# Adjacency tiles fetched during the norms, semaphores cleared by ranges, and typed features from split 16-bit products weighted by two engines

### What is the reference?

```python
def _L0_gnn_ref(h, adj, W1, W2, b):      # h 4096x128, W1 128x16, W2 16x128x128
    node = h @ W1
    hw = jnp.einsum('nc,kcf->nkf', h, W2)
    x = jnp.einsum('nk,nkf->nf', node, hw)
    x = adj @ x
    x = x + node @ b
    return jax.nn.relu(x)
...
x = x + _L0_gnn_ref(_layernorm(x), adj, ...)   # then L0_ffn: top-2 of 8 experts
x = x + _L1_gnn_ref(_layernorm(x), adj, ...)   # softmax over neighbours; then L1_ffn: heads
x = x + _L2_gnn_ref(_layernorm(x), adj, ...)   # softmax over neighbours; then L2_ffn: 6 experts
x = x + _L3_gnn_ref(_layernorm(x), adj, ...)   # normalised adjacency product; then L3_ffn
```

### Which lines change?

Three things change. The four buffers and the landing semaphores of an adjacency stream are allocated at the head of the graph layer, and the first four fetches are issued by the norm stage behind its weight loads; the stages only refill. Semaphores are cleared by ranges of consecutive numbers, one instruction a range. In the typed features `xT` and the type matrices are split into a high and a low 16-bit part, and each product is three 16-bit products into one bank; six banks form a ring. Each tile has four banks: VectorE weights two of them, ScalarE the other two (eight instructions of 128 columns each), VectorE adds the halves (1024 columns), GpSimd adds eight blocks to four (512 columns) and four to two (256 columns), and VectorE adds the last two (128 columns). `node` is now the transpose of `nodeT` and the loops are unrolled. The removed lines of the typed features stand in the listing above; the same edits of the calls in the layers `l1`, `l2` and `l3` are left out.

```diff
--- before.py
+++ after.py
@@ -59,13 +59,24 @@
     def begin_layer(self):
         self.layer, self.sems = ExitStack(), []
 
+    def runs(self):
+        left, found = sorted(s.num for s in self.sems), []
+        while left:
+            n = 1
+            while n < len(left) and left[n] == left[0] + n:
+                n += 1
+            found.append(range(left[0], left[0] + n))
+            left = left[n:]
+        return found
     def end_layer(self):
 
         with self.nc.Block() as block:
             @block.gpsimd
             def _(pool):
-                for s in self.sems:
-                    pool.sem_clear(s)
+                for run in self.runs():
+                    pool.sem_clear(run)
         self.layer.close()
 
 
@@ -99,7 +110,36 @@
             sp.wait_ge(stored, 16)
 
 
-def norm_stage(core, loads, tag, proj=None):
+class TileStream:
+    DEPTH = 4
+    def __init__(self, core, own, src, tag):
+        self.src = src
+        self.buf = own.enter_context(core.nc.sbuf_tensor(tag + "_tiles", [P, self.DEPTH, N], FP32))
+        self.landed = [core.sem(f"{tag}landed{i}") for i in range(self.DEPTH)]
+    def start(self, sp):
+        for q in range(self.DEPTH):
+            sp.dma_start(self.buf[:, q:q + 1, :], self.src[:, q:q + 1, :]).then_inc(self.landed[q], 16)
+    def refill(self, sp, it, q):
+        return sp.dma_start(self.buf[:, q:q + 1, :], self.src[:, ds(it * self.DEPTH + q, 1), :]).then_inc(
+            self.landed[q], 16)
+def adj_columns(adjT):
+    return adjT.rearrange("t p j i -> p t (j i)")
+def adj_rows(adj):
+    return adj.rearrange("(t p) j -> p t j", p=P)
+def norm_stage(core, loads, tag, proj=None, ahead=None):
 
 
 
@@ -123,6 +163,8 @@
             def _(sp):
                 for dst, src in loads:
                     sp.dma_start(dst, src).then_inc(loaded, 16)
+                if ahead is not None:
+                    ahead.start(sp)
                 if loads:
                     sp.wait_ge(loaded, 16 * len(loads))
 
@@ -568,117 +610,210 @@
     K = NODE_K
     KB = GW // D
     NB = K // KB
+    HALF_K, HB = K // 2, NB // 2
+    RING, BUFS = 6, 3
     with ExitStack() as own:
...
+        def sb(name, shape, dt=FP32):
+            return own.enter_context(nc.sbuf_tensor(f"{tag}_{name}", shape, dt))
+        xs, w2s = sb("xs", [P, 2, N], FP16), sb("w2s", [P, 2, K * D], FP16)
+        nodeT, node = sb("nodeT", [K, 2, GW]), sb("node", [P, T, K])
+        byvec = core.xn[:, 0:BUFS * HALF_K, :].rearrange("p (b k) d -> p b k d", k=HALF_K)
+        four = core.xn[:, BUFS * HALF_K:T, :].rearrange("p (b k) d -> p b k d", k=KB)
+        byact, two = sb("byact", [P, BUFS, HALF_K, D]), sb("two", [P, 4, 2, D])
+        node_made, node_in = core.sem(tag + "node_made"), core.sem(tag + "node_in")
+        w_high, w_split = core.sem(tag + "w_high"), core.sem(tag + "w_split")
+        x_high, x_split = core.sem(tag + "x_high"), core.sem(tag + "x_split")
         small = core.sem(tag + "small_ready")
         nodeT_in = core.sem(tag + "nodeT_in")
...
         skipped = core.sem(tag + "skip_sums")
         skip_in = core.sem(tag + "skip_in")
         hw_full = core.sem(tag + "hw_full")
...
+        vec_read, act_read = core.sem(tag + "vec_read"), core.sem(tag + "act_read")
+        halved, summed, paired = core.sem(tag + "halved"), core.sem(tag + "summed"), core.sem(tag + "paired")
+        taken = core.sem(tag + "pair_taken")
+        bank_of = lambda t, q: core.psum[(t * NB + q) % RING]
         with nc.Block() as block:
             @block.gpsimd
             def _(pool):
...
+                nc.gpsimd.memset(R[:, :, D:D + 1], 1.0)
+                def split(g):
+                    cols = slice(g * GW, (g + 1) * GW)
+                    pool.wait_ge(x_high, g + 1)
+                    nc.gpsimd.tensor_tensor(xs[:, 1, cols], core.xT[:, cols], xs[:, 0, cols],
+                                            ALU.subtract).then_inc(x_split, 1)
+                split(0)
+                split(1)
+                for t in range(T):
+                    pool.wait_ge(halved, t + 1)
+                    a, p, z = byvec[:, t % BUFS, :, :], four[:, t % 2, :, :], two[:, t % 4, :, :]
+                    nc.gpsimd.tensor_tensor(p, a[:, 0:KB, :], a[:, KB:2 * KB, :], ALU.add).then_inc(summed, 1)
+                    pool.drain()
+                    if t >= 4:
+                        pool.wait_ge(taken, t - 3)
+                    nc.gpsimd.tensor_tensor(z, p[:, 0:2, :], p[:, 2:4, :], ALU.add).then_inc(paired, 1)
+                    if t % GT == 1 and t // GT + 2 < G:
+                        split(t // GT + 2)
 
             @block.tensor
             def _(pe):
...
+                def small_products(g):
+                    cols = slice(g * GW, (g + 1) * GW)
+                    if g >= 1:
+                        pe.wait_ge(node_in, g)
+                    nc.tensor.matmul(core.psum[6][0:K, :], w1, core.xT[:, cols], start=True,
+                                     stop=True).then_inc(small, 1)
+                def node_products(g):
+                    pe.wait_ge(nodeT_in, g + 1)
                     for r in range(GT):
...
+                        last = nc.tensor.transpose(core.psum[6][:, r * K:(r + 1) * K],
+                                                   nodeT[:, g % 2, r * P:(r + 1) * P], core.ident[0:K, 0:K])
+                    last.then_inc(node_made, 1)
+                def skip_products(g):
+                    pe.wait_ge(nodeT_in, g + 1)
+                    if g >= 1:
+                        pe.wait_ge(skip_in, g)
                     for r in range(GT):
...
+                        last = nc.tensor.matmul(core.psum[7][:, r * P:(r + 1) * P],
+                                                nodeT[:, g % 2, r * P:(r + 1) * P], b, start=True, stop=True)
+                    last.then_inc(skipped, 1)
+                small_products(0)
+                node_products(0)
+                for t in range(T):
+                    g, r = t // GT, t % GT
+                    if r == 0:
+                        pe.wait_ge(x_split, g + 1)
+                    for q in range(NB):
+                        n = t * NB + q
+                        if t == 0:
+                            pe.wait_ge(w_split, q + 1)
+                        if n >= RING:
+                            ot, oq = (n - RING) // NB, (n - RING) % NB
+                            pe.wait_ge(vec_read if oq < HB else act_read, ot * HB + oq % HB + 1)
+                        split_product(nc, bank_of(t, q)[:, :], xs, w2s, slice(t * P, (t + 1) * P),
+                                      slice(q * GW, (q + 1) * GW)).then_inc(hw_full, 1)
+                    if r == 0:
+                        skip_products(g)
+                    if r == 1 and g + 1 < G:
+                        small_products(g + 1)
+                    if r == 2 and g + 1 < G:
+                        node_products(g + 1)
 
             @block.scalar
             def _(act):
...
+                def high(g):
+                    cols = slice(g * GW, (g + 1) * GW)
+                    nc.scalar.activation(xs[:, 0, cols], core.xT[:, cols], ACT.Copy).then_inc(x_high, 1)
+                def take_node(g):
                     act.wait_ge(small, g + 1)
...
+                    if g >= 2:
+                        act.wait_ge(skipped, g - 1)
+                    nc.scalar.activation(nodeT[:, g % 2, :], core.psum[6][0:K, :], ACT.Copy).then_inc(nodeT_in, 1)
+                high(0)
+                take_node(0)
+                for q in range(NB):
+                    cols = slice(q * GW, (q + 1) * GW)
+                    nc.scalar.activation(w2s[:, 0, cols], w2[:, cols], ACT.Copy, scale=WEIGHT_UNIT).then_inc(w_high, 1)
+                high(1)
+                for t in range(T):
+                    g, r = t // GT, t % GT
+                    if r == 0:
+                        act.wait_ge(node_in, g + 1)
+                    if t >= BUFS:
+                        act.wait_ge(halved, t - BUFS + 1)
+                    for q in range(HB, NB):
+                        act.wait_ge(hw_full, t * NB + q + 1)
+                        for k in range(KB):
+                            full = q * KB + k
+                            last = nc.scalar.activation(byact[:, t % BUFS, full - HALF_K, :],
+                                                        bank_of(t, q)[:, k * D:(k + 1) * D], ACT.Copy,
+                                                        scale=node[:, t, full:full + 1])
+                        last.then_inc(act_read, 1)
+                    if r == 1 and g + 1 < G:
+                        take_node(g + 1)
+                    if r == 2:
+                        act.wait_ge(skipped, g + 1)
+                        nc.scalar.activation(skip[:, g * GT:(g + 1) * GT, :],
+                                             core.psum[7][:, :].rearrange("p (r d) -> p r d", d=D),
+                                             ACT.Copy).then_inc(skip_in, 1)
```

(127 more changed lines are left out.)

### What did one profiled run look like?

One profiled execution on the slowest core, in us unless ns is written; L12 is line 12 of the kernel. 1 busy time (PEld: TensorE's weight loads), 2 busy tenths in 40 slices (PEclk: granted clock), 3 DMA queues, 4 the chain that ended last, 5 costly groups with the idle time before them and its releaser, 6 DMA issues. The chain is left out here.

```text
span 5469.1 us, 78388 instructions
## 1 busy us (share of the span) xinstructions
PE 4606.8 (84%) x28144; PEld 2678.5 (49%) x28144; DVE 3511.0 (64%) x5338; ACT 2659.9 (49%) x2941; POOL 721.1 (13%) x1577
## 2 busy tenths in 40 slices
PE   6686958885899988999899998999738886685999
PEld 2375748883333333333333333333327884574766
DVE  8886558884666645665456645666159995786444
ACT  1164437764555545555455563555315564463222
POOL 0000000003322123211232123311100000001000
PEclk9898979997999979999799997999859998897999
DMA  0192014430000000000000000000004420292000
GB/s 23 62 349 99 0 62 154 153 123 4 1 1 1 1 1 1 1 1 1 1 1 1 1 1 1 1 1 1 0 32 183 169 107 12 97 339 88 0 0 15
DMA packets 36053, 285.56 MB, mean 52 GB/s; under 512 B 5989, under 2 KB 16797, under 8 KB 19197
## 3 DMA queue, kind: packets, MB, share of 16 engines
q1 hardware_dynamic: 35837, 282.82, 14.0%
HBM read 280.71 MB, written 2.10 MB: 52 GB/s over the span
## 5 line engine op out<-in xcount | busy, mean ns | idle before, releaser
L1809 DVE TENSOR_REDUCE l1f_pm<-banks 128x1 f32<-128x512 f32 (+3 forms) x2304 | 1376.1, 642 | 798.3 <-PE banks L1573 475.2
L1676 ACT ACTIVATE l1f_PT<-banks 128x1024 f32<-128x1024 f32 (+3 forms) x1152 | 1064.2, 951 | 937.8 <-PE banks L1598 717.7
L1614 PE MATMUL banks<-l1f_PT,l1f_V 128*64 128x512 f32 (+3 forms) x4608 | 1052.4, 578 | 0.0
L1573 PE MATMUL banks<-l1f_kT,l1f_qT 96*128 96x512 f16 (+3 forms) x2304 | 814.9, 388 | 109.1 <-POOLq L1717 43.1
L1598 PE MATMUL banks<-l1f_qT,l1f_kT 99*128 99x512 f16 (+3 forms) x2304 | 663.4, 366 | 2.1 <-ACT l1f_qT L1667 1.8
L1573 PEld LDWEIGHTS banks<-l1f_kT,l1f_qT 96*128 96x128 f16 x2304 | 225.4, 100 | 684.7 <-DVE l1f_pm L1809 324.8
L1614 PEld LDWEIGHTS banks<-l1f_PT,l1f_V 128*64 128x64 f32 x4608 | 284.1, 138 | 505.1 <-issue 431.2
L1598 PEld LDWEIGHTS banks<-l1f_qT,l1f_kT 99*128 99x128 f16 x2304 | 213.1, 99 | 181.6 <-ACT l1f_PT L1676 36.2
L1180 PE MATMUL banks<-l1g_R,l1a_PT 128*128 128x129 f32 x2048 | 261.9, 282 | 31.7 <-ACT l1a_PT L1111 21.9
L1180 PE MATMUL banks<-l2g_R,l2a_PT 128*128 128x129 f32 x2048 | 256.2, 278 | 33.0 <-ACT l2a_PT L1111 29.5
L1180 PEld LDWEIGHTS banks<-l1g_R,l1a_PT 128*128 128x128 f32 x2048 | 244.8, 195 | 46.4 <-ACT l1a_PT L1111 29.6
(11 more groups left out here) (414 smaller groups left out, 7498.2 us busy)
## 6 DMA issues: line engine op xcount, KB each, us to landing
l0a_at<-adjT_dram SPq DMA_DIRECT2D x32, 2048.0 KB, 8.9
l1a_A<-adj_dram SPq DMA_DIRECT2D x32, 2048.0 KB, 8.2
l2a_A<-adj_dram SPq DMA_DIRECT2D x32, 2048.0 KB, 8.2
l3a_at<-adjT_dram SPq DMA_DIRECT2D x32, 2048.0 KB, 8.8
l3f_w<-L_ffn_w_dram SPq DMA_DIRECT2D x2, 1364.0 KB
out_dram<-x_nat SPq DMA_DIRECT2D x1, 2048.0 KB, 8.7
l2f_w<-L_ffn_expert_w_dram SPq DMA_DIRECT2D x3, 384.0 KB, 5.0
l0f_w<-L_ffn_W_dram SPq DMA_DIRECT2D x1, 1024.0 KB, 5.3
```

The lines of the kernel that those rows point to most:

```text
L1573: last = nc.tensor.matmul(bank[:, 0:width], h.qT[0:STACK, u // QS % QBUFS, e, r * P:(r + 1) * P], h.kT[0:STACK, n % 2, c * GW:c * GW + wid ...
L1614: last = nc.tensor.matmul(core.psum[7][ee * VW:(ee + 1) * VW, lo:GW], h.V[:, n % 2, j, :], h.PT[:, k % SLOTS, ee, lo:GW], start=(j == 0), ...
L1676: nc.scalar.activation(h.PT[:, k % SLOTS, :, lo:GW], core.banks[:, b:b + 2, lo:GW], ACT.Exp, scale=ROOT).then_inc(s["exped"], 1)
L1809: nc.vector.tensor_reduce(h.pm[:, r, c:c + 1], ring_bank(x)[:, 0:width], AX.X, ALU.max).then_inc(s["m_read"], 1)
```

### How fast was the old version?

| | |
|---|---|
| time before, median of 3 | 5476.77 us (5470.74 to 5483.15) |
| the profiled execution: time, span | 5470.89 us, 5469.1 us |
| mean granted TensorE clock | 0.921 of full |
| busy, of the span | PE 84%, DVE 64%, ACT 49%, POOL 13% |
| typed features: first memset to first instruction of the next stage | 33.56 to 251.52 us |
| in 34 to 248 us: busy PE, DVE, ACT, POOL; granted clock | 160.29, 194.75, 9.46, 4.78 us; 0.90 |
| first adjacency fetch issued, `l0a`, `l1a`, `l2a`, `l3a` | 251.79, 784.16, 4089.81, 4753.26 us |
| first split of an adjacency tile in `l0a` | 259.96 us |
| heads stage and its norm (`l1f`, `l1m`): first load to the next layer's first load | 1262.60 to 4058.20 us |

### What was predicted before the run?

VectorE was taken to bound the typed features before, ScalarE after, at some 3.2 us a tile. 5477 - 102 (typed features) - 28 (fetches) - 8 (clearing) = 5339 us, range 5308 to 5375 us 8 times in 10.

### Did it help?

Run time went down by 2.7%.

The kernel after takes 5326.27 us (median of four, 5325.58 to 5327.76) against 5476.77 us: ratio 0.9728, 95% interval 0.9716 to 0.974, so 150.5 us or 2.7% less. The profiled executions, 5470.89 and 5327.76 us, lie 143.1 us apart.

What follows compares the result with a forecast made beforehand.

Steps and rivals of the forecast that it cites:

- The gain of the typed features: Typed features of the first graph layer: without VectorE's reduce and half its weighting, 218 us becomes 116, saving 102 us.
- The pace: Typed features: ScalarE, with eight reads of 128 columns and its copies, sets some 3.2 us a tile, 102 us.
- the start and the tail: Typed features: splits at the start and the tail add 14 us to the 102 us of tiles.
- The fetches: Adjacency products and attention stages: no wait for the first landing, about 6 and 8 to 12 us each, 28 together.
- The two times of the forecast itself: First adjacency product, before: ScalarE's other work was done at 255.5 us, its first split stood at 260.0.
- The clearing: Layer boundaries: clearing semaphores by ranges shortens them, where VectorE waits up to 4.8 us; 8 us over nine.
- The three terms: Whole kernel: savings of 102 us in the typed features, 28 in first fetches and 8 in semaphore clearing.
- the feared loss: Heads, 2796 us: a fallen granted clock makes them 5.5% longer, losing 154 us, kernel 5493 us; chance of slower 0.015.

### Why was the prediction right in its sum and wrong about the engine that sets the pace?

The forecast was 5339 us (5308 to 5375), faster; 5326.27 us was measured. The main cause is the rewritten typed features, whose stage fell from 218.0 to 115.6 us, 102.4 us of the 143.1 between the profiled executions. VectorE had set its time with a reduce of 3.63 us and four weighted banks a tile; its busy time fell from 194.75 to 108.94 us.

- **The gain of the typed features: 102 us forecast, 102.4 measured.** The reason given, that VectorE's 3.63 us reduce goes and half of its weighting moves, carries most of it. With the 32-bit products put back into the new kernel the stage took 143.2 us and the kernel 5353.34 us. So about 28 us come from the 16-bit products, where the rest is as in the new kernel, and about 75 us from that rest. It is mainly the new division of the work, but the unrolled loops and the ring of six banks belong to it and were not tried alone; before, VectorE stood idle for only 19 of 214 us. That the 16-bit products alone would have brought little, with VectorE setting the pace, follows from the trace of before but was not tried.
- **The pace: wrong.** The step said that ScalarE sets some 3.2 us a tile. ScalarE's reads do last 0.386 us, above the 0.28 to 0.37 that was extrapolated, but eight of them run in 2.17 us, since each starts before the last has ended; with its other copies ScalarE was busy 2.6 us a tile and idle a quarter of the time. The Trainium skill's "ScalarE: Activation LUTs" (What ACT_TABLE_LOAD costs) states about 280 ns + 0.833 ns a column for an activation with one per-partition operand, and some 93 ns of overlap back to back. The trace agrees with the first, 386 ns at 128 columns. It does not agree with the second: eight in 2.17 us start 0.255 us apart, an overlap of 0.13 us.
- **What sets it: two limits of nearly the same size.** VectorE was sized at 2.9 us and GpSimd at 2.1 as if they ran apart. But instructions of the two that read all their operands from SBUF wait for each other: the last addition of VectorE takes 0.81 us beside GpSimd's addition and 0.29 us with that left out (medians), VectorE's pace is 3.35 us in the steady stretch, and GpSimd was busy 3.1 us a tile. TensorE was sized at 2.6 to 3.2 us from its twelve products alone, and these do take 2.7; with the small products that it makes once every four tiles it takes 3.27 us. So VectorE with GpSimd is the tighter limit by some 2%, and TensorE stands right behind it. Without GpSimd's additions VectorE was busy 2.9 us a tile, as forecast, but TensorE kept its 13.07 us for four tiles and the stage took 111.6 us, the 4 us off the tail. With one product of three, the additions kept, it took 115.1 us. Only with both taken away did it fall, to 95.6 us. So the right sum rests on errors that met, ScalarE too slow and the others too fast, and that is luck; the start and the tail, put at 14 us, took 11, counting 32 tiles at 3.27 us.
- **The fetches: 28 us forecast, 25 measured.** With the first fetches put back into the stages the four graph layers grew by 25.3 us, the attention stages by 7.9 and 9.1 and the adjacency products by 4.4 and 3.9. The products were put at 6 us each and gain 4: with the late fetch ScalarE splits the features for 3.94 us while the first tile lands, and only the 4.35 us behind that are a wait. The two times of the forecast itself, 255.5 and 260.0 us, lie 4.5 apart.
- **The clearing: 8 us forecast, 8 to 12 measured.** The kernel before cleared its semaphores with instructions of 44 ns, one each; VectorE's six visible waits fell from 17.9 to 5.5 us. With the clearing one by one put back these waits grew by 12.2 us, and the layers without the heads by 8.0. The kernel took 11 us more by the ratios to before and 17.2 us by the medians, of which 7.5 stand in the heads. The start of the heads is not among the six, as constants are made there too.
- **What was left: start and other stages.** The forecast starts from the median 5476.77 us, the trace of before is of an execution of 5470.89 us. The three terms were put at 138 us and measured at 136 to 140 together, and the profiled executions lie 143.1 apart. The heads alone, which no edit touched, took from 2790.5 to 2800.0 us in the eight traces, so the rest cannot be assigned. The other 7.4 us of the measured 150.5 are no term of the change: the profiled execution before lay 5.9 us below its median and the one after 1.5 us above.
- **The clock: the feared loss did not come.** The heads took 2792.5 us where they had taken 2795.6, at a granted clock of 0.92 in both. In the typed features, where TensorE now works without a gap, it rose from 0.90 to 0.98 over the stage; how much of the gain that is was not tried. The first experts, untouched, took 1.9 us more at a clock of 0.89 instead of 0.90, in spite of a shorter clearing; that is not explained further.

### What carries over to other kernels?

When one engine's longest instruction is removed, sum up every other engine per tile with all its small work, and take the distance from one start to the next, not the duration, for engines that overlap their own instructions: here ScalarE's eight durations add up to 3.1 us a tile and take 2.2. Two engines that are both without a gap in the profile are told apart only by relieving each in turn, and then both: 111.6, 115.1 and 95.6 us here against 115.6. Transfers that need no result of the stage ahead, and housekeeping between barriers, are small gains that can be read from the first waits of each stage: 25 and 8 to 12 us here. Terms of that size need the waits or the layers as evidence, since an untouched stage of 2790 us moved by 9.5 us between traces.

### What did the runs show of the hardware?

- An addition of VectorE with both operands in SBUF and one of GpSimd, which reads SBUF too, do not run together. In the typed features GpSimd's addition of 256 columns took 1.55 us beside VectorE's of 1024 columns, and 0.755 us where slower 32-bit products of TensorE kept them apart. VectorE's weighting, with one operand in PSUM, kept its 0.68 us. By the Trainium skill's "SBUF — State Buffer" (Who interferes with whom; SBUF: two separate sides) the two engines share one port pair as an exclusive lock that the first to start holds for its whole instruction. The trace agrees: an addition of GpSimd started 0.17 us behind VectorE's of 1024 columns, waited for it and ended 0.59 us after it, and VectorE's next addition, started meanwhile, ended 0.15 us after GpSimd's.
- Such a wait is counted as busy time. From 60 to 100 us VectorE's 40.00 of 40 us fell to 35.56 us when GpSimd's additions were left out, with the work of VectorE unchanged.
- Clearing a semaphore took 44 ns of GpSimd's queue, a range 113 ns in the median and 331 ns at most: the trace has 14 clearing instructions with ranges and 246 with one for each semaphore.
